# Second norm by tokens: rows scaled and shifted by GpSimd in the sixth chunk, gate sums taken from the router's product

## The edit

LayerNorm's weight and shift are now applied by tokens, before the turn. GpSimd multiplies the rows by their scale (`rs2`), by the weight as a row, and adds the shift as a row; ScalarE takes the mean squares with `accum_out`, GpSimd makes the root, ScalarE scales, TensorE turns the result, and ScalarE copies it out as `hn`, which has two buffers now. The weight and shift as rows come from one product at the start. The sums for decay and beta come out of the router's product, which is 8 columns wider, and VectorE scales and shifts them by tokens. The products for "rms" and "ab" are gone, as are ScalarE's logarithm and exponential for the norm. GpSimd's scales of the first norm move from the fifth chunk to the fourth, ScalarE's first norm from the sixth to the fifth. VectorE turns the values and clears the state before it takes the inverse.

```diff
@@ GpSimd @@
+            def scaled_h(g):
+                if not g:
+                    pool.wait_ge(rows_ready.sem, 1)
+                pool.wait_ge(xn_ready.sem, xn_ready.at(g, 1))
+                pool.tensor_tensor(hx, xn_[g % 3][:], bc_last(rs2[:, :], P), ALU.mult).then_inc(h_scaled.sem, 1)
+                pool.wait_ge(h_scaled.sem, h_scaled.at(g, 1))
+                pool.tensor_tensor(hx, hx, bc_mid(g_row, TILES), ALU.mult).then_inc(h_scaled.sem, 1)
+                pool.wait_ge(h_scaled.sem, h_scaled.at(g, 2))
+                pool.tensor_tensor(hx, hx, bc_mid(b_row[:, :], TILES), ALU.add).then_inc(h_ready.sem, 1)
+
+            def roots(g):
...
+                pool.wait_ge(hms_ready.sem, hms_ready.at(g, 1))
+                rsqrt_into(rho[:, :], hms[:, :], rtmp[:, :], K_EPS, link).then_inc(rho_ready.sem, 1)
+                pool.wait_ge(rho_ready.sem, rho_ready.at(g, 1))
+                pool.tensor_tensor(zscale[:], rs2[:], rho[:], ALU.mult)
+                link(pool.tensor_tensor(zshift[:], bc_mid(b_ab[:, :], TILES), bc_last(rho[:, :], 2 * H), ALU.mult))
+                pool.tensor_tensor(zshift[:], zshift[:], bc_mid(rowb[:, 0:2 * H], TILES), ALU.add) \
+                    .then_inc(zscale_ready.sem, 1)
...
-                    if after is not None and c == 4:
+                    if after is not None and c == 3:
                         norm_scales(after)
+                    if after is not None and c == 5:
+                        scaled_h(after)
+                    if after is not None and c == 7:
+                        roots(after)
@@ ScalarE @@
-            def normalise_again(g):
-
-                act.wait_ge(xn_ready.sem, xn_ready.at(g, 1))
+            def mean_squares(g):
+
+                act.wait_ge(h_ready.sem, h_ready.at(g, 1))
                 for t in range(TILES):
-                    ins = act.activation(xs[:, t, :], xn_[g % 3][:, t, :], ACT.Copy, scale=rs2[:, t:t + 1])
-                ins.then_inc(xs_ready.sem, 1)
-
-            def features(g):
+                    ins = act.activation(hn_[g % 2][:, t * P:(t + 1) * P], hx[:, t, :], ACT.Square, scale=P ** -0.5,
+                                         accum_out=hms[:, t:t + 1])
+                ins.then_inc(hms_ready.sem, 1)
+
+            def root_norm(g):
+
+                act.wait_ge(rho_ready.sem, rho_ready.at(g, 1))
+                for t in range(TILES):
+                    ins = act.activation(hx[:, t, :], hx[:, t, :], ACT.Copy, scale=rho[:, t:t + 1])
+                ins.then_inc(hx_ready.sem, 1)
...
-                if c == 5 and after is not None:
-                    normalise(after)
                 if c == 6 and after is not None:
-                    normalise_again(after)
+                    mean_squares(after)
+                if c == 7 and after is not None:
+                    root_norm(after)
...
+                    if after is not None and c == 4:
+                        normalise(after)
                     early(p, g, c)
...
                 gelu(r, 15)
                 if after is not None:
-                    features(after)
+                    features(after, "xnT", xnT_[after % 2])
                 gelu(r, 16)
-                if after is not None:
-                    feature_squares(after)
                 gelu(r, 17)
                 if g is not None:
                     merge(g)
                 if after is not None:
-                    rms(after)
+                    features(after, "hnT", hn_[after % 2])
@@ VectorE @@
+                    dve.wait_ge(zscale_ready.sem, zscale_ready.at(g, 1))
+                    dve.tensor_tensor(zab[:], both[:, :, E:], bc_last(zscale[:, :], 2 * H), ALU.mult) \
                         .then_inc(emptied(g, "router"), 1)
...
+                    dve.tensor_tensor(zab[:], zab[:], zshift[:], ALU.add).then_inc(zab_ready.sem, 1)
...
                 if g is not None:
                     scale(p, g)
+                    dve.memset(state[:], 0.0).then_inc(s_ready.sem, 1)
+                    to_columns(g)
                 product(r, 17)
                 if g is not None:
                     take_inverse(g, link_a)
-                    to_columns(g)
-                    dve.memset(state[:], 0.0).then_inc(s_ready.sem, 1)
...
-                if after is not None:
-                    new_hn(after)
@@ TensorE @@
+                    n = E + 2 * H
                     for t in range(TILES):
-                        ins = pe.matmul(bank(g, "router")[:, t * E:(t + 1) * E], xnT_[g % 2][:, t * P:(t + 1) * P], wrout[:],
+                        ins = pe.matmul(bank(g, "router")[:, t * n:(t + 1) * n], xnT_[g % 2][:, t * P:(t + 1) * P], wrout[:],
                                         start=True, stop=True)
                     ins.then_inc(filled(g, "router"), 1)
-                    pe.wait_ge(*room(g, "ab"))
-                    for t in range(TILES):
-                        ins = pe.matmul(bank(g, "ab")[:, t * 2 * H:(t + 1) * 2 * H], hn[:, t * P:(t + 1) * P],
-                                        wproj[:, W_AB:W_AB + 2 * H], start=True, stop=True)
-                    ins.then_inc(filled(g, "ab"), 1)
...
                 if after is not None:
-                    features(after)
+                    features_x(after)
...
                     if after is not None:
-                        rms(after)
+                        features_h(after)
```

More of the change, by code:

```diff
@@ L82, in features @@
     def features(g):
-        dense.extend((name, g, hf) for name in ("xnT", "xsT") for hf in range(2))
+        dense.extend(("xnT", g, hf) for hf in range(2))
     def steps(r, places):
@@ L92, in first @@
         features(g)
-        dense.extend(("rms", g, hf) for hf in range(2))
+        dense.extend(("hnT", g, hf) for hf in range(2))
+    dense.append(("rows", 0))
     first(0)
@@ L108, in _jobs @@
             break
-        small, keys = [("router", r), ("ab", r)], [("qkv", r, 1, hf) for hf in range(2)]
+        small, keys = [("router", r)], [("qkv", r, 1, hf) for hf in range(2)]
         dense += [("qkv", r, 0, hf) for hf in range(2)] + (small + keys if r else keys + small)
@@ L120, in _jobs @@
         if r + 1 < groups:
-            dense += [("rms", r + 1, hf) for hf in range(2)]
+            dense += [("hnT", r + 1, hf) for hf in range(2)]
         dense += [("mergeZ", r)]
@@ L162, in build @@
         w2 = sb("w2", [P, P])
-        wrout = sb("wrout", [P, E])
+        wrout = sb("wrout", [P, E + 2 * H])
+        b_row = sb("b_row", [P, P])
+        b_ab = sb("b_ab", [P, 2 * H])
+        hms = sb("hms", [P, TILES])
+        rho = sb("rho", [P, TILES])
+        rtmp = sb("rtmp", [P, TILES])
+        zscale = sb("zscale", [P, TILES])
+        zshift = sb("zshift", [P, TILES, 2 * H])
         vecs = sb("vecs", [P, V_COLS])
@@ L179, in build @@
         xn_ = [sb(f"xn{k}", [P, TILES, P]) for k in range(3)]
-        hT = sb("hT", [P, N])
-        hn = sb("hn", [P, N])
+        hn_ = [sb(f"hn{k}", [P, N]) for k in range(2)]
         xnT_ = [sb(f"xnT{k}", [P, N]) for k in range(2)]
@@ L208, in build @@
         lmax = sb("lmax", [P, TILES])
-        lsh = sb("lsh", [P, TILES, E])
         er = sb("er", [P, TILES, E])
@@ L252, in build @@
         xin_flat = xin[:, :, :].rearrange("p t d -> p (t d)")
-        xs = tiles(xin_flat)
-        mcum = chunks(hT[:, :])
+        hx = tiles(xin_flat)
+        g_row = cst[:, C_MEAN:C_MEAN + P]
         beta_rows = rl[:, 1, :].rearrange("p (t h r) -> p t h r", h=H, r=C)
@@ L298, in build @@
         xn_ready = Signal("xn_ready", 1)
-        xs_ready = Signal("xs_ready", 1)
+        hx_ready = Signal("h_normed_ready", 1)
         xx2_ready = Signal("residual_sum_ready", 1)
         xres_loaded = Signal("x_again_loaded", 16)
-        hsq_ready = Signal("hsq_ready", 2)
-        rms_ready = Signal("rms_ready", 1)
-        hn_ready = Signal("hn_ready", 1)
+        rows_ready = Signal("norm_rows_ready", 0)
+        h_scaled = Signal("h_scaled", 2)
+        h_ready = Signal("h_ready", 1)
+        hms_ready = Signal("h_mean_squares_ready", 1)
+        rho_ready = Signal("h_root_ready", 1)
+        zscale_ready = Signal("gate_scales_ready", 1)
+        zab_ready = Signal("gate_sums_ready", 1)
+        pool_r = Signal("pool_chain_root", 2)
+        er_shifted = Signal("router_shifted", 1)
         er_ready = Signal("router_exp_ready", 1)
@@ L330, in build @@
         pt_ready = Signal("pt_ready", 1)
+        vtok_ready = Signal("values_in_columns_ready", 1)
         down_done = Signal("down_done", 2 * BLKS)
@@ L374, in copied, with mcum @@
             return free[b].sem, n + 2
+        def mcum(g):
+            return chunks(hn_[(g + 1) % 2][:, :])
         def half(ap2d, hf):
@@ L452, in load_next @@
             def load_next(g):
-                sp.wait_ge(*full_of(g, "rms", 1))
+                sp.wait_ge(*full_of(g, "hnT", 1))
                 load(g + 1)
@@ L572, in sums @@
                 if p + 2 < groups:
```

(100 more changed lines are left out.)

19 lines of the change are left out of this document (5 added, 14 removed).

## What the kernel has to compute

```python
x = x + _L0_attn_ref(_layernorm(x), ...) + _L0_ffn_ref(_layernorm(x), ...)   # x: 32 x 256 x 128

# attention, input x already normalised once
h = _layernorm(x, ln1_g, ln1_b)            # (x - m) * rsqrt(v + 1e-5) * g + b
h = _rmsnorm(h, rms_in_w)                  # h * rsqrt(mean(h * h) + 1e-6) * w
q, k, v = (_causal_conv_silu(h @ W, conv_w) for each of Wq, Wk, Wv)   # q, k then _l2norm
g = -jnp.exp(A_log) * jax.nn.softplus(h @ Wa + dt_bias)
beta = jax.nn.sigmoid(h @ Wb)
o = _gated_delta_rule(q, k, v, g, beta)    # 4 heads, state 32 x 64 each, 256 steps
o = _rmsnorm(o, o_norm_w) * jax.nn.silu(h @ Wg)
x = x + o @ Wo
out = jax.nn.gelu(_layernorm(x, ln2_g, ln2_b) @ W2 + b2) + x

# feed-forward: 2 shared experts, 16 routed of which each token takes 4, width 64
probs = jax.nn.softmax(xt @ router_w.T)
gate = top 4 of probs, the rest 0
out = shared(xt) + sum over e of (gelu(xt @ up_e) * gate_e) @ down_e
```

## Where the time went without the edit

| | before |
|---|---|
| median of three runs | 1008.54 us |
| profiled execution, its time | 1004.91 us |
| its span | 1003.0 us |
| TensorE busy | 867.2 us (86%) |
| TensorE weight loads busy | 608.3 us (61%) |
| VectorE busy | 719.6 us (72%) |
| ScalarE busy | 602.7 us (60%) |
| GpSimd busy | 302.4 us (30%) |
| chain that ended last | TensorE 51%, VectorE 20%, ScalarE 14%, issue 7%, DMA 4%, GpSimd 1% |
| granted TensorE clock, mean | 0.948 |
| one round (hn of group 0 at 27.8 us, of group 7 at 795.4 us) | 109.7 us |

### Profiler output for the unedited kernel

The page is one execution under the profiler, slowest core; times in us unless marked ns, Lnnn a source line. Parts: engine busy times, 40 slices in busy tenths (PEclk is TensorE's granted clock), DMA queues, the critical chain, the costliest instruction groups (busy, mean ns, idle before and its releaser), DMA issues.

```text
span 1003.0 us, 43171 instructions
## 1 busy us (share of the span) xinstructions
PE 867.2 (86%) x19304; PEld 608.3 (61%) x19376; DVE 719.6 (72%) x1811; ACT 602.7 (60%) x1071; POOL 302.4 (30%) x380
## 2 busy tenths in 40 slices
PE   2685898899989999899989999999989999887964
PEld 1353575566666666666666665666666666655752
DVE  1557486778779777878779777878779776875352
ACT  5664576476946586476946587476946587243322
POOL 1040014242334223342334223342334223242141
PEclk9788999999999999999999999999999999978996
DMA  3134031331144021431144021431144021430100
GB/s 107 43 87 116 14 86 47 85 89 34 55 109 120 14 86 41 121 81 35 54 106 123 14 80 40 121 87 34 55 103 125 14 58 41 121 87 13 34 25 21
DMA packets 116937, 68.38 MB, mean 68 GB/s; under 512 B 71952, under 2 KB 97808, under 8 KB 116752
## 3 DMA queue, kind: packets, MB, share of 16 engines
q1 hardware_dynamic: 116752, 65.62, 24.1%
HBM read 52.49 MB, written 13.11 MB: 65 GB/s over the span
## 4 chain that ended last, share of the span: by engine, by line
PE 51%; DVE 20%; ACT 14%; issue 7%; DMA 4%; POOL 1%; SPq 1%; POOLq 0%; ACTq 0%; DVEq 0%
PE ps L1307 19%; PE ps L1326 18%; PE ps L1467 7%; DVE conv L926 3%; DVE raw L1206 3%; DVE raw L1207 3%; ACT raw L828 2%; DMA rl<-scratch_a_dram 2%; PE ps L1526 2%; PE ps L1313 2%; ACT conv L648 2%; DMA scratch_a_dram<-raw 2%; DVE vtok L1123 2%; PE ps L1361 2%; DVE hid L1136 1%
## 5 line engine op out<-in xcount | busy, mean ns | idle before, releaser
L1467 PEld LDWEIGHTS ps<-wdown,hid 128*128 128x128 f32 x1152 | 154.7, 203 | 51.8 <-issue 35.6
L1467 PE MATMUL ps<-wdown,hid 128*128 128x128 f32 x1152 | 165.8, 291 | 8.7 <-DVE hid L1136 8.0
L1307 PE MATMUL ps<-xnT,wup 128*128 128x512 f32 x288 | 161.9, 645 | 9.6 <-ACT raw L838 5.5
L926 DVE SCALAR_TENSOR_TENSOR conv<-raw,vecs,conv 128x1024 f32<-128x1024 f32 x96 | 123.9, 1291 | 14.5 <-ACT conv L648 12.2
L552 POOL TENSOR_TENSOR og<-og,ogate 128x128 f32<-128x128 f32 x128 | 92.1, 741 | 138.4 <-DVE og L1167 128.9
L814 ACT ACTIVATE delta<-ps 128x256 f32<-128x256 f32 x64 | 24.3, 380 | 179.7 <-PE ps L1326 179.7
L522 POOL TENSOR_TENSOR omr<-oms,small 128x4 f32<-128x4 f32 x64 | 24.3, 379 | 349.7 <-DVE oms L1160 349.7
L1307 PE MATMUL ps<-hn,wproj 128*128 128x512 f32 x192 | 103.5, 658 | 6.4 <-DVE hn L1057 3.2
L1136 DVE TENSOR_TENSOR hid<-hid,gates 128x512 f32<-128x512 f32 x128 | 91.2, 719 | 20.5 <-ACT hid L801 19.5
L801 ACT ACTIVATE hid<-ps 128x512 f32<-128x512 f32 x144 | 80.9, 597 | 29.2 <-PE ps L1307 28.9
L523 POOL TENSOR_TENSOR orr<-omr,small 128x4 f32<-128x4 f32 x64 | 74.1, 1158 | 5.0
(11 more groups left out here) (153 smaller groups left out, 1803.8 us busy)
## 6 DMA issues: line engine op xcount, KB each, us to landing
gates<-scratch_gate_dram SPq DMA_DIRECT2D x256, 128.0 KB, 3.1
xin<-in_x_dram SPq DMA_DIRECT2D x8, 512.0 KB, 4.7
xres<-in_x_dram SPq DMA_DIRECT2D x8, 512.0 KB, 4.7
scratch_a_dram<-raw SPq DMA_DIRECT2D x8, 512.0 KB, 2.8
rl<-scratch_a_dram SPq DMA_DIRECT2D x32, 128.0 KB, 3.6
scratch_t_dram<-raw SPq DMA_DIRECT2D x8, 512.0 KB, 2.7
rl<-scratch_t_dram SPq DMA_DIRECT2D x32, 128.0 KB, 3.9
out_dram<-xres SPq DMA_DIRECT2D x8, 512.0 KB, 3.8
```

Of the source, the lines that this page charges most:

```text
L926: ins = dve.scalar_tensor_tensor(out=cv, in0=raw[b4][:, :, i:i + T], scalar=w, in1=cv, op0=ALU.mult, op1=ALU.add)
L1307: pe.matmul(bank(g, *job), lhs, rhs, start=True, stop=True).then_inc(filled(g, *job), 1)
L1467: ins = pe.matmul(ps[:, BANK_Y, t * P:(t + 1) * P], h[:, t * P:(t + 1) * P], wdown[:, m, :], start=(m == 0 and t == 0), stop=(m == BLKS - ...
```

## Measured

Run time went up by 6.1%.

The changed kernel took 1078.12 us (median of four runs, 1064.41 to 1084.18) against 1007.72 us before (median of four, 1003.6 to 1016.45). The ratio is 1.061, 95% interval 1.054 to 1.068: about 62 us slower. The ratio leaves out executions more than 1.5% above the fastest of the same kernel, two of the changed kernel's four; the medians alone differ by 70 us.

A forecast was written before the change was run, and what follows sets the result against it. TensorE, alternating with VectorE, was taken to bound the round, VectorE's inversion pacing one stretch. Gains 5.4 us against losses 6.3: about +0.9 a round, +6 over seven, +2 at the start, 1008.5 + 8 = 1016.5; predicted 1016, range 992 to 1036.

The forecast's parts named there:

- VectorE standing still under GpSimd: Sixth chunk: three added GpSimd operations of 1024 columns hold up VectorE's inversion, costing about 6.5 us a round before slack.
- The wait for the root: Eighth chunk: ScalarE waits for GpSimd's root; GeLU, product and turned inverse up to 3.9 us later, counted as 2.
- TensorE's slack: Stretch paced by VectorE's inversion: TensorE's 2.2 us of slack absorb part of the 6.5 us loss, leaving 4.3.
- The start: Start of the kernel, where the longer chain is bare: about 2 us added.
- The gate-sum products gone: TensorE: removing the eight gate-sum products gains 2.0 us a round.
- The turn of the values ahead of the inverse: VectorE's turn ahead of the merged inverse's wait, and hn's product gone: next round's first chunk about 2.0 us earlier.
- The mean-square product gone: TensorE: removing this 1.98 us product gains 1.4 us a round, since it partly runs beside a ScalarE copy.

## Review

### Why the prediction was wrong

The prediction was 1016 us with a range up to 1036; the ratio of 1.061 puts the change at about 1069 us. It named both stalls at the right place: VectorE held up under three GpSimd operations in the sixth chunk, and ScalarE waiting in the eighth for a root that GpSimd makes. But it added up a round to only 0.9 us more. One full round went from 112.8 to 124.0 us, 11.2 more: 5.1 and 4.0 us in the two stages with a stall, 1.5 and 3.7 in the stages behind them, where the granted clock was 0.74 and 0.71, less 0.7 and 2.4 elsewhere. Of the 10.3 us a round that the prediction missed, 5.2 lie in those two stages at a low clock, for which it had no term, 2.0 in the stall for the root, 0.8 in the stall under GpSimd, and 2.3 in gains that came out smaller.

**The main cause.** GpSimd's three operations of 1024 columns in the sixth chunk (1.89, 2.40 and 2.34 us) keep VectorE standing at the inversion that paces the round: the stage took 15.2 us instead of 10.1. With nothing else changed, three such operations added to the old kernel took it from 1004 to 1051 us (ratio 1.048); cut to 8 columns in the new kernel they took 46 of its 62 us with them. The second cause is ScalarE's scaling by the root, which stands ahead of a GeLU that VectorE and TensorE wait for: with those eight activations moved behind it, 35 us went. With both gone the kernel was about 1% faster than before, ratio 0.988.

**VectorE standing still under GpSimd: right.** In the old kernel one VectorE operation beside a wide GpSimd one took 2.46 us instead of 0.42; in the new one steps of 56 columns took 2.25 and 2.38 us instead of 0.22. That agrees with the Trainium skill, SBUF — State Buffer, section "SBUF: two separate sides": it describes the port pair that the two engines share as a lock which one operation holds to its end while the other is blocked, and names VectorE operations with two SBUF inputs among those that it concerns. These are such operations.

**The clock: left out, the largest miss.** No term of the sum had it, and the two stages where it was low have 5.2 of the 11.2 us of that round. At the first stall it is shown: TensorE stood 5.28 us, and the stage after that ran at a granted clock of 0.74 and took 10.6 us; with idle products in that same wait it ran at 1.00 and took 9.2. The last stage but one of the round, which merges the inverse, took 17.1 us at 1.00 before and 20.8 at 0.71 after. The Trainium skill, TensorE: Matmul & The Clock Gate, section "HAM oscillation — how this bites in real kernels", tells of a loop whose waits put TensorE back to half clock each time; the first stall behaves so. The merge stage does not: with idle products in TensorE's wait ahead of it the clock also fell (0.57), and with both stalls gone the stage still took 21.3 us on average, as in the changed kernel, against 17.3 before. Its 4 us a round come with the change but not from the stalls.

**The wait for the root: right, but halved without a reason.** It was worked out as up to 3.9 us later and counted as 2. The stage went from 9.6 to 13.6 us, and back to 9.5 when the scalings stood behind the GeLU. The run times bear out that both stalls lie in series on one chain (inversion, its way through memory, GeLU, turned inverse, merge), and neither hid the other: removed singly they give 35 and 46 us, together 74.

**TensorE's slack: wrong, but worth only 0.8 us.** The prediction took 2.2 us off the 6.5, because TensorE was busy for only 21.2 us of 23.4 over the last three chunks, which left 4.3; the stage lost 5.1. In that idle time TensorE was itself waiting, 1.3 us for VectorE and 0.9 for ScalarE. Idle time of the engine that waits cannot absorb a delay of the engine it waits for. The old kernel with the three operations alone lost 6.7 us there (10.2 to 16.9). In the changed kernel the first operation ran partly beside two VectorE operations that read PSUM and took their usual time (1.27 us for both), which may be why it lost less.

**The start: 2 us forecast.** The first recurrence began 6.1 us later (124.5 instead of 118.4 us).

**The gains.** The gate-sum products gone: 2.0 us forecast; the first two chunks of a round took 23.6 us before and 21.9 after. The whole stretch up to the sixth chunk gained only 0.7 us in that round, and 1.7 on average over six. The turn of the values ahead of the inverse: 2.0 forecast, 2.4 measured (6.0 to 3.6 us). The mean-square product gone: 1.4 forecast, none seen; with both stalls out, in a round at full clock, the merge stage took 17.3 us against 17.1, though TensorE's work in it fell from 16.45 to 15.04.

**What stays open.** Why the clock falls in the merge stage of the new kernel when nothing waits there. It didn't with the three GpSimd operations added to the old kernel (1.00 in all six full rounds), so something else in the change brings it. Four idle products a round in place of the removed work made the stage no longer, at 21.3 us, but left the stretches in five of six rounds. Whether the kind of work in that stage, small products, has a share in it wasn't tried.

### What to carry to other kernels

Before work goes to an idle GpSimd, look at what VectorE does in the same microseconds: three wide GpSimd operations cost the round most of their own length, 6.7 of 7.2 us added to the old kernel and 5.1 of 6.6 in the changed one, though GpSimd was busy only 30% of the time. Read slack on the engine that sets the pace, never on the one that waits for it. And an in-order engine that waits for a small result passes its wait to all that stands behind it: place the consumer after the work that others need, and where TensorE will stand for some microseconds, add a term for its clock: behind the 5.3 us here it was 1.5 us more.

### What was not expected of the hardware

- Half clock after a stall outlives the stall. TensorE's 512-column matmuls went from 592 ns to up to 1222 ns, and the stage behind a 5.28 us wait lost 1.5 us that idle products in the wait gave back.
- Executions of one kernel differ in time as in granted clock: the changed one took 1064.41 us at 0.899 and 1084.18 at 0.871. The spread does not follow the stalls. It was widest with both of them out, 988.33 us at 0.935 to 1031.32 at 0.881, and with the three GpSimd operations added to the old kernel it was 1048.45 to 1060.93 us.
- VectorE gets in one short operation between two wide GpSimd ones: three chained steps passed during the 7.18 us of three GpSimd operations, each taking 2.34 to 2.40 us.
- GpSimd's product with a scale per row took 1.89 us, the one with a row of weights 2.40 us, for the same 1024 columns.
